# A macaron block on one core: output weights split first in step 7, first output product in step 8, key blocks 3 and 2, later turn of the last batch

## The chip, the cores and the metric

One Trainium2 chip, one of its cores. The metric is the device time of one execution in microseconds (us); the median of three runs is given. The granted clock is the share of TensorE's full speed (2.4 GHz) that the chip allowed: 1.00 is 2.4 GHz, 0.50 is 1.2 GHz.

## What is computed

```python
# x is (4, 1024, 256) float32; 16 heads of 128; 4 experts, each with 256 inner columns
x = x + 0.5 * ffn(layernorm(x))       # tokens dealt in turn to 4 experts: silu(gate) * up, then down
x = x + attention(layernorm(x))       # q, k, v projections, rotary embedding, causal softmax, output projection
x = x + 0.5 * ffn(layernorm(x))
```

## The kernel before

**Split numbers.** Each float32 matrix is held as a high part (`_hi`, type fp32r) and the rest (`_lo`). A product a·b is three matmul passes, hi·hi, hi·lo and lo·hi (`passes`). High parts are written by ScalarE (ACT), low parts by VectorE (DVE) or GpSimd (POOL). Probabilities are turned by matmuls against an identity (L1400, plain float32).

**Three stages in one program.** The first feed-forward stage runs over 4 batches k with 4 experts e (`body(k)` on each engine), then attention over 32 pairs of heads (4 batches of 8 pairs), then the second feed-forward stage. The end of the first stage prepares attention's first pair: at k = 2, e = 0 SyncE (SP) issues `loads` (weights, the rotary table, the normalised and turned input of batch 0); at k = 2, e = 1 DVE scales the first q weights (`QUERY_SCALED`, L1202); at k = 3 TensorE (PE) makes q and k (`fill_ahead`), DVE multiplies with the table (`products`), POOL adds (`rotate`, L1040 and L1041), SP moves half rows within SBUF (`shift`). The stage's normalised result is turned by PE (`turn_out`, L651), split by ACT (`turn_out_hi`, L379) and DVE (`turn_out_lo`, L529) and stored by SP to DRAM (`xnt`), for each batch one batch later. For the last batch two of the four turns stand ahead of attention's first scores and two in its step 0. SP stores each result, waits until it has landed, and loads the next residual into the same place.

**Attention.** A pair n is 16 steps: s = 0 to 7 for the first head, 8 to 15 for the second; step s handles 128 query rows against all keys up to them (causal). The keys of a step are cut into chunks of at most 512 (`chunks`): steps 0 to 3 of a head have one (128 to 512 keys), steps 4 to 7 have two, 512 keys and then 128, 256, 384 or 512. A chunk passes: scores (PE, L1392), maximum (DVE, L1227 and L1235), exp (ACT, L1116), turn (PE, L1400), high part (ACT, L1123), low part (DVE, L1242), context (PE, L1411). In step s, PE works one step ahead on scores: first chunk's scores of s+1, then a projection product for the next pair (`QKV_FILLS`, L1350 and L1359), second chunk's scores of s+1, context, turn of s. At steps 0 and 8 the context of the previous four steps comes after the turn. The output products (PE, L1375) stand in steps 0, 2, 5, 6, 9, 11, 12, 13 (`OUT_FILLS`); number 4 is the first chunk's first, needs the newly split output weights, and stands in step 9 between the scores and the context.

**Order.** Nothing is scheduled at run time. Each engine executes its instructions in the order of its own program and waits on counting semaphores. In steps 6 to 8 POOL's order is: low part of k (L1047), rotation of q block 2 (`q2`), rotation of `q3` (step 7), low part of the output weights `w_lo_o` (L1022, step 7), low part of q of the next pair (step 8), rotation of `k2`. ACT's: high parts of step 6, exps of step 7, high part of k (L1100), exp of step 8, high part of the context, high parts of step 7, `w_hi_o` (L1165). Waits of PE that the change touches:

```python
            if w == 4:
                pe.wait_ge(w_lo_done, W_BEFORE + 4 * n + (1 if kind_of_body == "final" else W_INDEX["o"] + 1))
        ...
        def add_context(n, h, i):
            if i == 0:
                pe.wait_ge(ctx_lo_done, 4 * n + 2 * h + CTX_LO_DONE_CREDIT)
                pe.wait_ge(pt_lo_done, NCHUNK * n + 12 * h + PT_LO_DONE_CREDIT)
```

Of the kernel before, what the change touches and what calls it, by code (L numbers as in the profile page):

```python
# [22 lines left out]
P = 128  # L23
# [52 lines left out]

QUERY_SCALED = (2, 1)
WEIGHT_HI = {(2, 1): 0, (2, 2): 1, (2, 3): 2}  # L80
WEIGHT_LO = {(2, 2): 0, (2, 3): 1, (3, 0): 2}
# [7 lines left out]
def ffn_programs(nc, block, tag, src, dst, gate_up, down, ident, xnt, idn, banks, att):  # L89
# [90 lines left out]
    stored = signal("stored")  # L180
    xnt_stored = signal("xnt_stored")
    sp_own = signal("sp_own")
# [29 lines left out]

    @block.sync
    def _(sp):
# [14 lines left out]

        for k in range(B):  # L230
            for e in range(E):
                n = E * k + e
                if att and k == 2 and e == 0:

                    sp.wait_ge(xn_done, 2 * B)
# [4 lines left out]
                if post and e == out_step(k) + 1 and not is_first(k):  # L240
# [5 lines left out]
                sp.wait_ge(y_added, n + 1)  # L246
                sp.sem_inc(sp_own, 1)
                sp.dma_start(by_token(dst, k)[:, :, e], x_out[:, :, e]).then_inc(stored, 16)
                if not is_last(k):

                    sp.wait_ge(stored, 16 * n + 16)
                    if post:
                        sp.wait_ge(xn_out_done, n + 1)
                    sp.sem_inc(sp_own, 1)
                    load_residual(k + 1, e)
                if att and is_last(k):
                    if e == 1:
                        ahead["second_weights"]()
                    ahead["shift"](0, e)

        sp.wait_ge(stored, 16 * B * E)
# [3 lines left out]
        if post:  # L265

            for j, (kt, c) in enumerate(OUT_BANKS):
                sp.wait_ge(xo_lo_done, 4 * B - 3 + j)
                toks = slice(CH * c, CH * c + CH)
                sp.dma_start(xnt[B - 1, 0][:, kt, toks], f(xo_hi[:, kt, toks])).then_inc(xnt_stored, 16)  # L270
                sp.dma_start(xnt[B - 1, 1][:, kt, toks], f(xo_lo[:, kt, toks])).then_inc(xnt_stored, 16)

    @block.gpsimd
    def _(pool):
# [32 lines left out]
        def body(k):  # L307
            for e in range(E):
                if post and not (is_first(k) and e == 0):
# [7 lines left out]
                if att and is_last(k):  # L317
                    for idx in (2 * e, 2 * e + 1):
                        ahead["rotate"](0, idx)

# [17 lines left out]
    def _(act):  # L338
# [37 lines left out]
        def turn_out_hi(k, js):  # L376
            for j in js:
                act.wait_ge(xo_turned, 4 * k - 3 + j)
                act.activation(xo_part(xo_hi, j), ps_t[j % 2][:, :], ACT.Copy).then_inc(xo_hi_done, 1)  # L379
# [14 lines left out]
        def body(k):  # L394
            for e in range(E):
# [18 lines left out]
                if post and e == out_step(k):  # L414
                    if not is_first(k):
                        turn_out_hi(k, (2, 3))
                    for before in range(e):
                        normalise_out(E * k + before, before)
# [4 lines left out]
                if post and not 0 < e <= out_step(k) and not (is_first(k) and e == 0):  # L423
# [4 lines left out]
                if att and is_last(k) and e == E - 1:  # L428
                    for kind in range(2):
                        ahead["qk_high"](0, 0, kind, 0, None)  # L430

# [18 lines left out]
        if att:  # L450
            for idx in range(2):
                ahead["v_copy"](0, idx)
            for n in range(3, 5):
                ahead["weight_first"](n)
            normalise_out(E * B - 1, E - 1)
            for idx in range(2, 4):
                ahead["v_copy"](0, idx)
            act.wait_ge(xnt_stored, 32 * (B - 1) + XNT_STORED_CREDIT)
            turn_out_hi(B, range(2))

            att["rest"]["act_turn"] = lambda: turn_out_hi(B, range(2, 4))

    @block.vector
    def _(dve):
# [61 lines left out]
        def turn_out_lo(k, js):  # L526
            for j in js:
                dve.wait_ge(xo_hi_done, 4 * k - 3 + j)
                dve.tensor_tensor(xo_part(xo_lo, j), ps_t[j % 2][:, :].rearrange("p (e q) -> p e q", q=P),  # L529
# [24 lines left out]
        def body(k):  # L554
            for e in range(E):
# [14 lines left out]
                if att and is_last(k):  # L570
                    for idx in (2 * e, 2 * e + 1):
                        ahead["products"](0, idx)
# [14 lines left out]
                if post:  # L587
                    result_stats(n, e)
                    if e == out_step(k) and not is_first(k):
# [24 lines left out]
        if att:  # L614
            result_mean_var(E * B - 1, E - 1)
            result_moments(E * B - 1, E - 1)
            ahead["scale_q"](1)
            turn_out_lo(B, range(2))

            att["rest"]["dve_turn"] = lambda: turn_out_lo(B, range(2, 4))  # L620

    @block.tensor
    def _(pe):
# [17 lines left out]
        def turn_out(k, js, freed):  # L641

            pe.wait_ge(xn_out_done, E * k)
            for j in js:
                if j < 2:
# [4 lines left out]
                for e in range(E):  # L650
                    last = pe.transpose(ps_t[j % 2][:, P * e:P * e + P], xn_out[:, c, e, P * kt:P * kt + P], idn[:, :])  # L651
# [32 lines left out]
        def body(k):  # L684
            for e in range(E):
# [12 lines left out]
                if att and is_last(k):  # L698
                    for at in (2 * e, 2 * e + 1):
# [4 lines left out]
                        ahead["fill_ahead"](at)  # L704
                if post and e == out_step(k) and not is_first(k):
# [4 lines left out]
                if post and e == out_step(k) and not is_first(k):  # L710
# [9 lines left out]
        if att:  # L720
            for at in range(8, 12):
                ahead["fill_ahead"](at)
            turn_out(B, range(2), (xo_lo_done, 4 * B - 5))

            att["rest"]["pe_turn"] = lambda: turn_out(B, range(2, 4), None)

    if att:
        att["rest"].update(y_added=y_added, xo_lo_done=xo_lo_done, xnt_stored=xnt_stored, stored=stored, id_in=id_in)


STEPS = 2 * NT


def chunks(s):
# [3 lines left out]
    return [(first + c, c, min(CH, P * (i + 1) - CH * c)) for c in range(i // 4 + 1)]  # L738
# [25 lines left out]
OUT_FILLS = {0: 0, 2: 1, 5: 2, 6: 3, 9: 4, 11: 5, 12: 6, 13: 7}  # L764
# [20 lines left out]
def attention_parts(nc, src, dst, xnt, wq, wk, wv, wo, rope, mask, idn, banks):  # L785
# [33 lines left out]
    pt_hi = [sb("pt_hi0", [P, 4, CH], "sig", 0, F32R), sb("pt_hi1", [P, 8, CH], "xo_hi", 0, F32R)]  # L819
    pt_lo = [sb("pt_lo0", [P, 4, CH], "inner", 0, F32R), sb("pt_lo1", [P, 8, CH], "x_out", 0, F32R)]  # L820
# [82 lines left out]

    def sync_program(sp):
        w_dram = {"q": wq, "k": wk, "v": wv}

        def load_raw(w, pair):
            if w == "o":

                view = wo[bass.ds(pair * 2 * HD, 2 * HD), :].rearrange("(h p) d -> p h d", p=P)  # L910
            else:
                view = w_dram[w][:, bass.ds(pair * 2 * HD, 2 * HD)].rearrange("(k p) n -> p k n", p=P)
            sp.dma_start(raw[w][:, :, :], view).then_inc(raw_in[w], 16)

# [30 lines left out]
        def body(n, b, p, kind, store=True):  # L945
# [4 lines left out]
            def next_raw(w, at):  # L950
# [3 lines left out]
                load_raw(w, (p + at) % PAIRS)  # L954

            if kind == "last":

                if not store:
                    sp.wait_ge(rest["xnt_stored"], 32 * (B + 3) + XNT_STORED_CREDIT)
# [19 lines left out]
        def loads():  # L979
            load_raw("q", 0)  # L980
            load_raw("k", 0)
            load_xt(0, 0)
            sp.dma_start(cs[:, :, :, :], rope).then_inc(rope_in, 16)
            load_raw("v", 0)
            load_xt(0, 1)
            sp.dma_start(msk[:, :], mask).then_inc(const_in, 16)
            load_raw("o", 0)

        def second_weights():
            for n, w in enumerate(W_FIRST[:3]):  # L990
                sp.wait_ge(w_lo_done, n + 1)
                load_raw(w, 1)

        def main():
            for n, w in enumerate(W_FIRST[3:]):
                sp.wait_ge(w_lo_done, 3 + n + 1)
                load_raw(w, 2)
# [18 lines left out]
    def pool_program(pool):  # L1016
# [39 lines left out]
        def body(n, b, kind_of_body):  # L1056
            for s in range(STEPS):
                for j, (step, ahead, h, kind, half) in enumerate(QK_SPLITS):
                    if step == s and not (kind_of_body == "final" and ahead):
                        qk_low(QK_BEFORE + 8 * n + j + 1, h, kind, half)  # L1060
                if s in QKV_FILLS and QKV_FILLS[s][0] != "v" and kind_of_body != "final":
# [5 lines left out]
                for step, w, idx in weights_of(kind_of_body):  # L1067
                    if step == s:
                        used, count = {"v": (v_filled, 4 * n + 4), "o": (out_filled, 8 * n + 4 + OUT_FILLED_CREDIT),
                                       "q": (qk_filled, 8 * n + 14), "k": (qk_filled, 8 * n + 16)}[w]  # L1070
# [14 lines left out]
    def act_program(act):  # L1085
# [22 lines left out]
        def exps(n, s, slot_used=True):  # L1108
# [6 lines left out]
            for ci, c, k in chunks(s):  # L1115
                act.activation(probs[:, s % 2, CH * c:CH * c + k], ps_s[score_bank(ci)][:, 0:k], ACT.Exp,  # L1116
# [3 lines left out]
        def pt_high(n, s, ci, c, k):  # L1120
            i = s % NT
            act.wait_ge(p_turned, NCHUNK * n + ci + 1 + P_TURNED_CREDIT)
            act.activation(pt_hi[i // 4][:, 4 * c:4 * c + k // P, P * (i % 4):P * (i % 4) + P],  # L1123
# [7 lines left out]

        def body(n, b, kind_of_body):
            for s in range(STEPS):
# [4 lines left out]
                m, nxt = (n, s + 1) if s + 1 < STEPS else (n + 1, 0)  # L1138

# [4 lines left out]
                if kind_of_body == "first" and s == 0:  # L1144
                    rest["act_turn"]()
                if kind_of_body == "first" and s == 4:

                    act.wait_ge(rest["xnt_stored"], 32 * (B + 3) + XNT_STORED_CREDIT)
# [6 lines left out]
                for step, w, _ in weights_of(kind_of_body):  # L1155
                    if step == s:
                        if w == "q":
                            act.wait_ge(q_scaled, n + 3)
                        else:
                            act.wait_ge(raw_in[w], 16 * n + {"v": 32, "o": 16, "k": 48}[w])  # L1160

                        used, count = {"v": (v_filled, 4 * n + 4), "o": (out_filled, 8 * n + 4 + OUT_FILLED_CREDIT),
                                       "q": (qk_filled, 8 * n + 14), "k": (qk_filled, 8 * n + 16)}[w]
                        act.wait_ge(used, count)
                        act.activation(weight_view(w_hi[w], w), raw_view(w), ACT.Copy).then_inc(w_hi_done, 1)  # L1165
# [30 lines left out]
        return {"weight_first": weight_first, "v_copy": v_copy, "qk_high": qk_high, "main": main}  # L1196

    def vector_program(dve):
# [39 lines left out]
        def pt_low(n, s, ci, c, k):  # L1238
            i = s % NT
            at = (slice(4 * c, 4 * c + k // P), slice(P * (i % 4), P * (i % 4) + P))  # L1240
# [43 lines left out]
        def body(n, b, kind_of_body):  # L1284
            for s in range(STEPS):
# [13 lines left out]
                if kind_of_body == "first" and s == 0:  # L1299
                    rest["dve_turn"]()  # L1300
                if kind_of_body == "first" and s == 4:

                    dve.wait_ge(rest["stored"], 16 * B * E)
# [24 lines left out]
    def tensor_program(pe):  # L1328
# [50 lines left out]
        def scores(n, s, which):  # L1379
            h, i = divmod(s, NT)  # L1380
            ci, c, k = chunks(s)[which]
# [236 lines left out]
```

## Time and profile before

| | |
|---|---|
| median of 3 runs | 2113.3 us (2111.43 to 2115.1) |
| the profiled execution's own time | 2114.92 us |
| its span, first to last instruction | 2113.0 us |
| mean granted clock | 0.987 |
| PE, PE weight load | 2031.4 us (96%), 1896.4 us (90%) |
| DVE, ACT, POOL | 1640.6 us (78%), 1316.0 us (62%), 1094.7 us (52%) |

The busy share is an average over the three stages. Ends of matmuls are modelled, so the distance between the starts of two groups of matmuls says more than their durations. A time in a row is counted from the span's start.

### The profile page before, as it was taken

Reading aid. Unit: us, or ns where it says so; the run is one execution under the profiler, and the core shown is the slowest. Engines: PE = TensorE matmul, PEld = TensorE weight load, DVE = VectorE, ACT = ScalarE, POOL = GpSimd, SP = SyncE. Lnnn points to the kernel's source line nnn. Section 1 sums busy time; section 2 is a strip of 40 time slices with the busy share of each in tenths; the row PEclk is TensorE's granted clock in tenths of the full one; section 3 lists DMA queues with packets and bytes.
Section 4 is the critical chain, followed back from the end, with each engine's and each line's share of the span. In section 5 each row is a group of like instructions: output and inputs, shape, how many; then the busy total and the mean of one; then the engine's idle time right before and its main releaser. Section 6 shows DMA issues by size and latency. Waiting matters only on the chain. (4 is left out here: it accounts for less than half of the span.)

```text
span 2113.0 us, 47384 instructions
## 1 busy us (share of the span) xinstructions
PE 2031.4 (96%) x14400; PEld 1896.4 (90%) x14400; DVE 1640.6 (78%) x3849; ACT 1316.0 (62%) x3222; POOL 1094.7 (52%) x1072
## 2 busy tenths in 40 slices
PE   6879999999999999999999999999999999999768
PEld 6878999999999999999999999999999999998668
DVE  7767788788777778887887777777878887777675
ACT  5656666666666666666666666666666666666453
POOL 4465555555455455555554555455555555554143
PEclk9989999999999999999999999999999999999979
DMA  5562111111212111111321111112231111111053
GB/s 183 197 214 76 51 50 45 43 44 42 84 52 72 45 50 50 50 45 47 84 69 53 50 39 40 50 50 69 69 85 42 45 37 50 46 34 50 21 192 109
DMA packets 106393, 143.81 MB, mean 68 GB/s; under 512 B 10608, under 2 KB 71536, under 8 KB 105456
## 3 DMA queue, kind: packets, MB, share of 16 engines
q1 hardware_dynamic: 104624, 137.01, 22.9%
q10 hardware_dynamic: 1728, 6.29, 0.9%
q8 instruction: 21, 0.34, 0.1%
q14 instruction: 20, 0.16, 0.0%
HBM read 71.96 MB, written 20.97 MB: 44 GB/s over the span
## 5 line engine op out<-in xcount | busy, mean ns | idle before, releaser
L1116 ACT ACTIVATE probs<-ps_s,neg_max 128x512 f32<-128x512 f32 (+3 forms) x768 | 442.7, 585 | 242.6 <-DVE neg_max L1235 242.5
L1123 ACT ACTIVATE pt_hi<-ps_s 128x512 fp32r<-128x512 f32 (+3 forms) x768 | 349.3, 493 | 356.1 <-PE ps_s L1400 355.8
L1047 POOL TENSOR_TENSOR qk_lo<-qk_raw,qk_hi 128x512 fp32r<-128x512 f32 x256 | 327.6, 1291 | 457.1 <-ACT qk_hi L1100 456.9
L1242 DVE TENSOR_TENSOR pt_lo<-ps_s,pt_hi 128x512 fp32r<-128x512 f32 (+3 forms) x768 | 402.8, 552 | 205.6 <-ACT pt_hi L1123 199.9
L1400 PE MATMUL ps_s<-idn,probs 128*128 128x128 f32 x2304 | 338.7, 274 | 2.5 <-ACT probs L1116 2.4
L1392 PE MATMUL ps_s<-qk_hi 128*128 128x512 f32 (+3 forms) x768 | 283.8, 370 | 4.9 <-DVEq L1314 2.5
L1400 PEld LDWEIGHTS ps_s<-idn,probs 128*128 128x128 f32 x2304 | 266.2, 140 | 16.9 <-ACT probs L1116 4.1
L1411 PE MATMUL ps_c<-pt_hi,v_hi 128*128 128x512 f32 (+3 forms) x768 | 268.8, 350 | 11.7 <-DVE pt_lo L1242 11.7
L1392 PE MATMUL ps_s<-qk_lo,qk_hi 128*128 128x512 f32 (+3 forms) x768 | 267.6, 348 | 0.0
L1411 PE MATMUL ps_c<-pt_hi,v_lo 128*128 128x512 f32 (+3 forms) x768 | 266.0, 346 | 0.0
L1411 PE MATMUL ps_c<-pt_lo,v_hi 128*128 128x512 f32 (+3 forms) x768 | 265.8, 346 | 0.0
L1392 PE MATMUL ps_s<-qk_hi,qk_lo 128*128 128x512 f32 (+3 forms) x768 | 265.6, 346 | 0.0
L1053 POOL TENSOR_TENSOR v_lo<-v_raw,v_hi 128x1024 fp32r<-128x1024 f32 x64 | 153.6, 2400 | 153.2 <-ACT v_hi L1106 153.2
L1268 DVE SCALAR_TENSOR_TENSOR x<-ps_f,rden,x 128x256 f32<-128x256 f32 x512 | 222.1, 475 | 7.9 <-PE ps_f L1375 7.8
L1216 DVE TENSOR_TENSOR prod_a<-ps_f,cs 128x512 f32<-128x512 f32 x252 | 173.1, 687 | 33.8 <-PE ps_f L1359 29.3
L1040 POOL TENSOR_TENSOR qk_raw<-prod_a 128x256 f32<-128x256 f32 x256 | 189.7, 741 | 15.0 <-DMA qk_raw<-rot 8.1
L1235 DVE CUSTOM_DVE_ANT_0 ps_s<-ps_s,msk,neg_part 128x128 f32<-128x128 f32 (+3 forms) x256 | 141.6, 553 | 66.4 <-PE ps_s L1392 59.9
L1041 POOL TENSOR_TENSOR rot<-prod_b 128x256 f32<-128x256 f32 x256 | 190.1, 742 | 0.0
L1411 PEld LDWEIGHTS ps_c<-pt_hi,v_hi 128*128 128x128 f32 x768 | 145.3, 189 | 31.2 <-DVE pt_lo L1242 15.7
L1227 DVE TENSOR_REDUCE neg_part<-ps_s 128x1 f32<-128x512 f32 x256 | 172.7, 675 | 0.0
L1217 DVE TENSOR_TENSOR prod_b<-ps_f,cs 128x512 f32<-128x512 f32 x252 | 171.3, 680 | 0.0
L1375 PE MATMUL ps_f<-w_hi_o,ctx_hi 128*128 128x256 f32 x512 | 160.3, 313 | 4.0 <-DVE ctx_lo L1247 2.7
(134 smaller groups left out, 5700.4 us busy)
## 6 DMA issues: line engine op xcount, KB each, us to landing
qk_raw<-rot SPq DMA_DIRECT2D x256, 128.0 KB, 2.3
qk_raw<-qk_raw SPq DMA_DIRECT2D x128, 128.0 KB, 2.2
raw_q<-in_L_attn_Wq_dram SPq DMA_DIRECT2D x34, 256.0 KB, 2.6
raw_k<-in_L_attn_Wk_dram SPq DMA_DIRECT2D x34, 256.0 KB, 2.5
raw_v<-in_L_attn_Wv_dram SPq DMA_DIRECT2D x33, 256.0 KB, 2.8
raw_o<-in_L_attn_Wo_dram SPq DMA_DIRECT2D x32, 256.0 KB, 2.8
x<-x SPq DMA_DIRECT2D x16, 512.0 KB, 4.0
ffn_gu_raw<-_L_ffn_gate_up_proj_dram SPq DMA_DIRECT2D x8, 512.0 KB, 7.4
```

What stands on the lines that cost most here:

```text
L1040: pool.tensor_tensor(qk_raw[:, kind, 0, cols], prod_a[:, idx % 2, 0], prod_a[:, idx % 2, 1], ALU.subtract)
L1041: pool.tensor_tensor(rot2[:, g % 2, 256 * (t % 2):256 * (t % 2) + 256], prod_b[:, idx % 2, 0], prod_b[:, idx % 2, 1], ALU.add).then_inc(ro ...
L1047: pool.tensor_tensor(qk_lo[:, kind, h, toks], qk_raw[:, kind, h, toks], f(qk_hi[:, kind, h, toks]), ALU.subtract).then_inc(qk_lo_done, 1)
L1116: act.activation(probs[:, s % 2, CH * c:CH * c + k], ps_s[score_bank(ci)][:, 0:k], ACT.Exp, bias=neg_max[:, s % 4:s % 4 + 1], scale=-1.0 i ...
L1123: act.activation(pt_hi[i // 4][:, 4 * c:4 * c + k // P, P * (i % 4):P * (i % 4) + P], ps_s[score_bank(ci)][:, 0:k].rearrange("p (j q) -> p ...
L1216: dve.tensor_tensor(prod_a[:, idx % 2], pair, cs[:, t], ALU.mult)
L1227: dve.tensor_reduce(neg_part[:, s % 2:s % 2 + 1], own, AX.X, ALU.max, negate=True).then_inc(part_done, 1)
L1242: dve.tensor_tensor(pt_lo[i // 4][:, at[0], at[1]], ps_s[score_bank(ci)][:, 0:k].rearrange("p (j q) -> p j q", q=P), f(pt_hi[i // 4][:, at ...
L1268: last = dve.scalar_tensor_tensor(out=x[:, t], in0=fill_bank("o", w, n, final)[:, D * u:D * u + D], scalar=rden[:, h, t:t + 1], in1=x[:, t ...
L1392: last = pe.matmul(ps_s[score_bank(ci)][:, 0:k], q, kk, start=j == 0, stop=j == 2)
L1400: last = pe.transpose(ps_s[score_bank(ci)][:, P * j:P * j + P], probs[:, s % 2, CH * c + P * j:CH * c + P * j + P], idn[:, :])
L1411: last = pe.matmul(ps_c[:, first:], a, b, start=j == 0 and m == 0, stop=j == final and m == 2)
```

## The change

In every pair: ACT and POOL split the output weights first in step 7 (on POOL after the low part of k and the rotation of `q2`, which are step 6, and ahead of the rotation of `q3`); output product 4 moves from step 9 to step 8, between the turn and the context; in step 4 of each head the two chunks are 384 and 256 keys in place of 512 and 128; context of the second chunk waits at i = 0 for all but the last chunk's low part and at i = 2 for the last.

Around the start: the first weights are loaded from ACT's queue at k = 1, e = 3, and the q weights are scaled at (2, 2), with the splits that follow a step later each; SP stores a result without waiting for it and loads the residual one step later; the turn of the third batch is spread over (3, 2) and (3, 3); the last batch is turned wholly in attention's steps 0 and 1, in banks of its own, and stored in halves.

```diff
-QUERY_SCALED = (2, 1)
+FIRST_LOADS = (1, 3)
+QUERY_SCALED = (2, 2)
...
+        def store(n, k, e):
+            sp.wait_ge(y_added, n + 1)
+            sp.sem_inc(sp_own, 1)
+            sp.dma_start(by_token(dst, k)[:, :, e], x_out[:, :, e]).then_inc(stored[e % 2], 16)
+
+        def next_residual(n, k, e):
+            sp.wait_ge(stored[e % 2], 16 * (n // 2) + 16)
+            if post:
+                sp.wait_ge(xn_out_done, n + 1)
+            sp.sem_inc(sp_own, 1)
+            load_residual(k + 1, e)
...
-                if not is_last(k):
-
-                    sp.wait_ge(stored, 16 * n + 16)
...
+                store(n, k, e)
+                if n and not (is_last(k) and e):
+                    next_residual(n - 1, (n - 1) // E, (n - 1) % E)
...
+                if att and (k, e) == FIRST_LOADS:
+
+                    act.wait_ge(xn_done, 2 * B)
+                    act.sem_inc(act_own, 1)
+                    ahead["loads"]()
...
-            turn_out(B, range(2), (xo_lo_done, 4 * B - 5))
-
-            att["rest"]["pe_turn"] = lambda: turn_out(B, range(2, 4), None)
+
+            att["rest"]["pe_turn"] = lambda kt: turn_out(B, (2 * kt, 2 * kt + 1), (xo_lo_done, 4 * B - 4))
...
+def first_block(s, c):
+
+    return 3 if s % NT == 4 and c == 1 else 4 * c
...
-    return [(first + c, c, min(CH, P * (i + 1) - CH * c)) for c in range(i // 4 + 1)]
+    return [(first + c, c, min(P * (i + 1), P * first_block(s, c + 1)) - P * first_block(s, c)) for c in range(i // 4 + 1)]
...
-OUT_FILLS = {0: 0, 2: 1, 5: 2, 6: 3, 9: 4, 11: 5, 12: 6, 13: 7}
+OUT_FILLS = {0: 0, 2: 1, 5: 2, 6: 3, 8: 4, 11: 5, 12: 6, 13: 7}
...
                         qk_low(QK_BEFORE + 8 * n + j + 1, h, kind, half)
+                for step, w, idx in weights_of(kind_of_body):
+                    if step == s and w == "o":
+                        weight_lo(w, W_BEFORE + 4 * n + idx + 1, out_filled, 8 * n + 4 + OUT_FILLED_CREDIT)
                 if s in QKV_FILLS and QKV_FILLS[s][0] != "v" and kind_of_body != "final":
                     rotate(n + 1, QK_ORDER.index(QKV_FILLS[s]))
...
+                for step, w, _ in weights_of(kind_of_body):
+                    if step == s and w == "o":
+                        weight_high(n, w, out_filled, 8 * n + 4 + OUT_FILLED_CREDIT)
 
                 if len(chunks(nxt)) == 1 and not ends(s, kind_of_body):
                     exps(m, nxt)
...
+        def loads():
+            for w in "qkvo":
+                load_raw(act, w, 0)
...
                 pe.wait_ge(ctx_lo_done, 4 * n + 2 * h + CTX_LO_DONE_CREDIT)
+                pe.wait_ge(pt_lo_done, NCHUNK * n + 12 * h - 1 + PT_LO_DONE_CREDIT)
+            if i == 2:
+
                 pe.wait_ge(pt_lo_done, NCHUNK * n + 12 * h + PT_LO_DONE_CREDIT)
```

## Rows read from the trace of the kernel before

**Rows 1.** Windows: length, then busy us (instructions) of PE, PEld, DVE, ACT, POOL; granted clock; DMA.

```profile
1000.00:1500.00 500.00, 497.41 (x3523) 463.77 (x3522) 397.34 (x923) 320.88 (x813) 268.11 (x257) 1.00 0.21 57
...
154.00:160.00 6.00, 4.58 (x35) 3.93 (x34) 4.29 (x11) 4.61 (x10) 5.43 (x5) 1.00 0.93 246
```

**Rows 2.** Timeline of PE, steps 8 and 9 of one pair: start, us, instruction, idle before.

```profile
1046.02 0.27 PE L1400 MATMUL ps_s<-idn,probs 128*128 128x128 f32 x1
1046.58 0.50 PE L1411 MATMUL ps_c<-pt_hi,v_hi 128*128 128x512 f32 x1 [0.29 <-DVE pt_lo L1242]
...
1048.80 0.38 PE L1375 MATMUL ps_f<-w_hi_o,ctx_hi 128*128 128x256 f32 x1
...
1049.61 0.40 PE L1411 MATMUL ps_c<-pt_hi,v_hi 128*128 128x512 f32 x1
```

**Rows 3.** Timeline of POOL in the same steps.

```profile
1043.34 1.28 POOL L1047 TENSOR_TENSOR qk_lo<-qk_raw,qk_hi 128x512 fp32r<-128x512 f32 x1 [1.23 <-ACT qk_hi L1100]
1044.58 0.75 POOL L1040 TENSOR_TENSOR qk_raw<-prod_a 128x256 f32<-128x256 f32 x1
...
1045.97 0.74 POOL L1040 TENSOR_TENSOR qk_raw<-prod_a 128x256 f32<-128x256 f32 x1
...
1047.35 1.32 POOL L1022 TENSOR_TENSOR w_lo_o<-raw_o,w_hi_o 128x512 fp32r<-128x512 f32 x1
```

**Rows 4.** Timeline of ACT ahead of it.

```profile
1040.42 0.98 ACT L1123 ACTIVATE pt_hi<-ps_s 128x512 fp32r<-128x512 f32 x2 [0.79 <-PE ps_s L1400]
...
1042.61 0.64 ACT L1100 ACTIVATE qk_hi<-qk_raw 128x512 fp32r<-128x512 f32 x1
```

**Rows 5.** Timeline of PE, steps 0 and 1, product 0 ahead of the context.

```profile
1017.50 0.36 PE L1375 MATMUL ps_f<-w_hi_o,ctx_hi 128*128 128x256 f32 x1
...
1019.69 0.33 PE L1392 MATMUL ps_s<-qk_hi 128*128 128x384 f32 x1
...
1020.21 0.40 PE L1411 MATMUL ps_c<-pt_hi,v_hi 128*128 128x512 f32 x1
```

**Rows 6.** Timeline of PE, widths 512, 128 and 256 of the scores.

```profile
1003.07 0.28 PE L1392 MATMUL ps_s<-qk_hi 128*128 128x256 f32 x1
...
1003.43 0.71 PE L1400 MATMUL ps_s<-idn,probs 128*128 128x128 f32 x5
...
1026.20 0.40 PE L1392 MATMUL ps_s<-qk_hi 128*128 128x512 f32 x1
...
1026.90 0.28 PE L1359 MATMUL ps_f<-xt_hi,w_hi_k 128*128 128x256 f32 x1
...
1028.33 0.22 PE L1392 MATMUL ps_s<-qk_hi 128*128 128x128 f32 x1
...
1029.02 0.23 PE L1411 MATMUL ps_c<-pt_hi,v_hi 128*128 128x128 f32 x1
```

**Rows 7.** Timeline of PE and DVE in batches 1 and 2 of the first stage; SP's issue.

```profile
57.30 1.03 PE L651 MATMUL ps_s<-idn,ffn_xn_out 128*128 128x128 f32 x8
...
64.70 1.03 PE L638 MATMUL ps_s<-idn,ffn_xn 128*128 128x128 f32 x8
...
80.25 1.04 PE L651 MATMUL ps_s<-idn,ffn_xn_out 128*128 128x128 f32 x8
...
94.38 1.03 PE L638 MATMUL ps_s<-idn,ffn_xn 128*128 128x128 f32 x8
...
83.70 0.38 SPq L913 DMA_DIRECT2D raw_q<-in_L_attn_Wq_dram  x1
...
87.26 0.43 DVE L1202 TENSOR_SCALAR raw_q<-raw_q 128x512 f32<-128x512 f32 x1 [6.55 <-DMA raw_q<-in_L_attn_Wq_dram]
```

**Rows 8.** Timeline of POOL and PE at the end of the first stage.

```profile
134.64 0.72 POOL L1040 TENSOR_TENSOR qk_raw<-prod_a 128x256 f32<-128x256 f32 x1 [4.06 <-DMA qk_raw<-rot]
...
142.04 1.10 PE L651 MATMUL ps_s<-idn,ffn_xn_out 128*128 128x128 f32 x8 [1.80 <-ACT ffn_xn_out L366]
...
145.61 0.45 PE L1392 MATMUL ps_s<-qk_hi 128*128 128x128 f32 x1 [2.47 <-DVEq L1314]
```

More of the change, by code:

```diff
@@ L179, in ffn_programs @@
     xn_out_done = signal("xn_out_done")
-    stored = signal("stored")
+    stored = [signal(f"stored{parity}") for parity in range(2)]
     xnt_stored = signal("xnt_stored")
+    xnt_half = [signal(f"xnt_half{kt}") for kt in range(KT)]
     sp_own = signal("sp_own")
@@ L265, in _ @@
         if post:
[L267 to L271, printed above, removed]
+            for kt in range(KT):
+                store_turned(B - 1, kt, 4 * B - 2 + 2 * kt)
     @block.gpsimd
@@ L308, in body @@
             for e in range(E):
-                if post and not (is_first(k) and e == 0):
+                late = att and is_last(k) and e == E - 1
+                if post and not (is_first(k) and e == 0) and not late:
                     root_out(E * k + e - 1, (e - 1) % E)
@@ L319, in body @@
                         ahead["rotate"](0, idx)
+                if late:
+                    root_out(E * k + e - 1, (e - 1) % E)
         for c in range(NCH):
@@ L414, in body @@
                 if post and e == out_step(k):
-                    if not is_first(k):
+                    if not is_first(k) and not is_last(k):
                         turn_out_hi(k, (2, 3))
-                    for before in range(e):
-                        normalise_out(E * k + before, before)
+                    if not is_last(k):
+                        normalise_out(E * k, 0)
                 if e == 2 and k + 2 < B:
@@ L1143, in body @@
                     ctx_high(n, s // 4)
-                if kind_of_body == "first" and s == 0:
-                    rest["act_turn"]()
+                if kind_of_body == "first" and s < KT:
+                    rest["act_turn"](s)
                 if kind_of_body == "first" and s == 4:
-                    act.wait_ge(rest["xnt_stored"], 32 * (B + 3) + XNT_STORED_CREDIT)
+                    for parity in range(2):
+                        act.wait_ge(rest["stored"][parity], 8 * B * E)
                 for ci, c, k in chunks(s):
@@ L1155, in body @@
                 for step, w, _ in weights_of(kind_of_body):
[L1156 to L1165, printed above, removed]
+                    if step == s and w != "o":
+                        weight_high(n, w, *{"v": (v_filled, 4 * n + 4), "q": (qk_filled, 8 * n + 14),
+                                            "k": (qk_filled, 8 * n + 16)}[w])
                 for step, ahead, h, kind, half in QK_SPLITS:
@@ L1298, in body @@
                     ctx_low(n, s // 4)
-                if kind_of_body == "first" and s == 0:
-                    rest["dve_turn"]()
+                if kind_of_body == "first" and s < KT:
+                    rest["dve_turn"](s)
                 if kind_of_body == "first" and s == 4:
-                    dve.wait_ge(rest["stored"], 16 * B * E)
+                    for kt in range(KT):
+                        dve.wait_ge(rest["xnt_half"][kt], 64)
                 for work in chunks(s):
```

148 lines of the change are left out of this document (84 added, 64 removed).

## The prediction

> **What bounds the kernel now.** I read the windows first. In a stretch of 500 us in attention PE is busy for 497.4 at the full clock, DVE for 397, ACT for 321 and POOL for 268 [rows 1]. So in attention PE sets the time, and a PE wait in a pair is paid 32 times. I then followed PE through one pair by the starts of its groups and looked for places where a group starts later than the work before it asks for. There are two. In step 8 one transpose starts at 1046.02; the same lone transpose costs 0.03 where nothing waits, but the context starts at 1046.58, held by DVE's low part of step 7. In step 9 the output product starts at 1048.80 [rows 2], though its work ahead is done some 0.2 us sooner: POOL's `w_lo_o` runs from 1047.35 for 1.32, to 1048.67 [rows 3], and PE starts 0.13 later. In steps 0 and 1, where the product already stands ahead of the context, the stretch has neither wait [rows 5].
>
> The first stage is different: PE stands idle there. In batch 1 the stretch from the outgoing turn to the next incoming one takes 64.70 - 57.30 = 7.40 us, in batch 2 94.38 - 80.25 = 14.13, and DVE's row inside it waited 6.55 us for the first q weights, which SP issued at 83.70 [rows 7]. At the stage's end POOL's rotation waits 4.06 us for a moved half row, and PE waits 1.80 and 2.47 around the last batch's turn [rows 8].
>
> **Steps 8 and 9, per pair.** After the change the order is turn, product 4, context, scores, next context, as in steps 0 and 1, where product to next context takes 1020.21 - 1017.50 = 2.71 [rows 5]. Without a wait PE would ask for the product at 1046.05 and be at the context of step 9 at 1048.76, against 1049.61 [rows 2]: a gain of 0.85. But the product needs `w_lo_o`, and the change moves that past one rotation only. POOL's queue ahead of it is the low part of k (1043.34, after waiting 1.23 for ACT) and `q2`'s two adds (1044.58). `w_lo_o` takes the place of `q3`'s, at 1045.97 [rows 3], and ends at 1045.97 + 1.32 = 1047.29; with the same 0.13 PE starts at 1047.42, 1.37 late. The next context is then at 1047.42 + 2.71 = 1050.13, which is 0.52 later than before. This chain doesn't shrink when PE waits: POOL starts after ACT's 1042.61 to 1043.25, and that ACT stretch runs on without a gap from 1040.42, where ACT had waited for PE's own turn of step 6 [rows 4]. `w_hi_o` isn't the problem: it has ACT's free time after 1043.25. Relaxing the wait at i = 0 gives nothing more, as DVE's low parts, for which PE waited until 1046.58, are long there by then. `q3`'s rotation goes 1.32 later, and SP's `shift` behind it too, with the reload of the output weights behind that; the rows show no reader of it before step 15. So +0.52 in 31 pairs = +16.1. In the final pair POOL has no rotations, so the weights are there and the 0.85 is gained: -0.85. Bounds for the 0.52: with no lag between POOL and PE 0.39; if the 0.29 that DVE cost PE at the context [rows 2] came on top, 0.81.
>
> **Step 4's chunks, per head.** 512 columns of scores cost 1026.90 - 1026.20 = 0.70 [rows 6] and 384 cost 1020.21 - 1019.69 = 0.52 [rows 5]: -0.18. The 128-column scores and the 256-column context behind them take 1029.02 - 1028.33 = 0.69; 256 columns take 1003.43 - 1003.07 = 0.36 [rows 6], so the same pair becomes 0.72: +0.03. Together -0.15, in 64 heads -9.6. A pass of 128 columns saves so little because it is nearly as long as one of 256; the sum is bounded by -0.18 x 64 = -11.5 and by 0. The five transposes of step 4 and the elements of ACT and DVE stay the same.
>
> By the Trainium skill ("TensorE: Matmul & The Clock Gate", section "Back-to-back issue gap") an isolated matmul's gap is N / 2.4 + 2.5 ns. That is linear in the columns, and 384 + 256 would come out like 512 + 128, 272 ns a pass each: the 9.6 would be nothing and the time 9.6 us longer than my sum. The same section says that in a stream both the load and the matmul set the spacing, which is what 0.36 for 256 against 0.70 for 512 leaves room for.
>
> **Batch 2 of the first stage.** ACT issues the loads at k = 1, e = 3, so before the stretch that begins at 80.25, where SP's issue came at 83.70; SP no longer blocks on a stored result. The stretch should fall to batch 1's: -6.73. Four weight loads at ACT, 0.38 each as on SP [rows 7], put ACT back by about 1.6 ahead of the next sigmoid; half of that, 0.8, I let through to PE, as its next product needs the inner result. -5.9; bounds -6.7 and -3.
>
> **End of the first stage.** SP's earlier stores let the half rows be moved in time, so the 4.06 of POOL's wait goes. The last batch's turn, 145.61 - 142.04 = 3.57 ahead of the first scores [rows 8], goes from there and comes back in steps 0 and 1: PE's second group of 8 and one more round of ACT and DVE on two banks, for which I take 2.0 of the 3.57. -4.06 - 3.57 + 2.0 = -5.6; bounds -9 (nothing comes back, and more of POOL's lateness goes) and 0 (all comes back as waits of steps 1 to 4, the stores of 1 MB that DVE must wait for in step 4 among them).
>
> **The sum.** +16.1 - 0.85 - 9.6 - 5.9 - 5.6 = -5.85. The profiled execution took 2114.9, so 2109.1; it lies 1.6 above the runs' median, 2113.3, and against that the forecast is 2107.4. The likeliest case's own range is 2100 to 2114.
>
> **Rivals.**
> - *The output weights are in time* (0.06). Then 0.85 is gained in all 32 pairs: -27.2 - 9.6 - 11.5 = -48, 2065. It needs `w_lo_o` to end 1.37 us sooner than POOL's queue lets it. It would show as PE at L1375 starting right behind the lone transpose.
> - *The transfers themselves set the start* (0.10). The same bytes must land; the wait for the q weights would come back as one for the rotary table or the turned input at k = 3. Against it: the load landed about 3.5 us after its issue, so the issue was late, not the transfer [rows 7]. Price: all of the 11.5. The sum is then +5.65, 2119.0, slower; it decides once less than half of the 11.5 arrives.
> - *The wait in step 8 is longer still* (0.08), as when a rotation there also waits for a moved half row. Each 0.1 us costs 3.1; with 0.2 more it is 2113.6.
> - *The clock falls after that wait* (0.03). Each us of work done at half the clock costs one more; with three of them in each of 31 pairs the time is 2200. Against it: a window of 6 us with 1.4 us of PE idle was granted 1.00 [rows 1].
> - *The columns alone count in step 4* (0.03). If a pass cost its columns at 0.70 for 512, the 128-column scores would cost 0.18, not their share of 0.69, and the new cut nothing less: 2117.0. [Rows 6] speak against it: 128-column scores and a 256-column context together cost nearly twice one 256-column group. The Trainium skill's page on TensorE, named above, states such a line.
>
> **How the numbers follow.** The likeliest case has 0.70. A difference under 0.2%, 4.2 us, can hardly be told from none here. Of the 0.70, 0.50 lies below 2109.1 and 0.20 within 0.2%. With the first rival faster is 0.56; the others add 0.10 to the same (for 0.30) and 0.14 to slower. The range 2099 to 2118 leaves out the first rival, the clock, part of the second, and the tails of the likeliest. It takes in the bounds of the start (from -9 to -3 for its parts) and 0.1 us a pair either way for step 8.
>
> **What would show it.** In attention: `w_lo_o` directly behind `q2`'s adds on POOL; PE idle about 1.4 us ahead of L1375 in step 8, with POOL L1022 as its releaser; no wait on DVE's low part at the context of step 8; scores of 384 and 256 in step 4; a pair 0.2 us longer than before. In the first stage: no wait of DVE for the q weights, batch 2's stretch near 8 us, first scores near 132 in place of 145.61. I am wrong if a pair becomes shorter, or if attention's first steps take back what the first stage gained.

## The result, and the profile after

The changed kernel takes 2109.9 us (median of 20 runs, 2105.2 to 2111.9) against 2113.2 us (20 runs, 2109.9 to 2116.6) for the kernel before: a ratio of 0.9984, 95% interval [0.9977, 0.9991]. That is 3.3 us faster, 0.16%: on the faster side, but within the 0.2% that the prediction took as the line. It is inside the range of 2099 to 2118; the forecast of 2107.4 was 2.5 too low. The profiled execution took 2110.18 us, its span 2108.3 at a mean granted clock of 0.990.

The page of the changed kernel, its costliest group of output products and the engines' totals (line, engine, operation, busy us, mean ns, then idle time ahead of it and what ended it):

```profile
PE 2011.2 (95%) x14400; PEld 1894.4 (90%) x14400; DVE 1651.4 (78%) x3849; ACT 1313.9 (62%) x3222; POOL 1095.4 (52%) x1072
...
L1426 PE MATMUL ps_f<-w_hi_o,ctx_hi 128*128 128x256 f32 x512 | 161.2, 315 | 38.5 <-POOL w_lo_o L1060 32.6
```

The kernel before shows no such wait. What it lost ahead of the product of step 9 is too short for the list of PE's waits, which over 30 steady pairs has 0.3 a pair for DVE alone. First the kernel before, from 186 to 1925 us, then the changed one, from 175 to 1921 us (total, times, longest):

```profile
PE ps_c L1411 <- DVE pt_lo L1242: 8.7, 30, 0.3
```

```profile
PE ps_f L1426 <- POOL w_lo_o L1060: 32.6, 30, 1.1
PE ps_f L1410 <- DMA xt_lo<-xnt: 0.2, 1, 0.2
```

**Steps 8 and 9.** Timeline of PE in the changed kernel, the rows that answer to [rows 2], and of POOL and ACT, which answer to [rows 3, 4]:

```profile
1037.93 0.27 PE L1452 MATMUL ps_s<-idn,probs 128*128 128x128 f32 x1
1039.29 0.38 PE L1426 MATMUL ps_f<-w_hi_o,ctx_hi 128*128 128x256 f32 x1 [1.08 <-POOL w_lo_o L1060]
...
1040.10 0.39 PE L1463 MATMUL ps_c<-pt_hi,v_hi 128*128 128x512 f32 x1
...
1035.26 1.28 POOL L1085 TENSOR_TENSOR qk_lo<-qk_raw,qk_hi 128x512 fp32r<-128x512 f32 x1 [1.22 <-ACT qk_hi L1141]
1036.50 0.73 POOL L1078 TENSOR_TENSOR qk_raw<-prod_a 128x256 f32<-128x256 f32 x1
1037.20 0.73 POOL L1079 TENSOR_TENSOR rot<-prod_b 128x256 f32<-128x256 f32 x1
1037.90 1.26 POOL L1060 TENSOR_TENSOR w_lo_o<-raw_o,w_hi_o 128x512 fp32r<-128x512 f32 x1
...
1035.05 0.65 ACT L1179 ACTIVATE w_hi_o<-raw_o 128x512 fp32r<-128x512 f32 x1
```

The lone transpose starts at 1037.93 and the product at 1039.29, 1.36 later; where nothing waits it is 0.03 later. POOL's `w_lo_o` ends at 1037.90 + 1.26 = 1039.16, and PE starts 0.13 behind it. The high part on ACT has long been done. The context follows without a wait. PE's idle printed in brackets is 1.08, since a transpose's modelled end lies 0.27 behind its start; distances between starts say more.

**Step 4.** Timeline of PE, scores of 384 and 256 columns and what follows each, in place of 512 and 128 [rows 6]:

```profile
1018.27 0.34 PE L1444 MATMUL ps_s<-qk_hi 128*128 128x384 f32 x1
...
1018.80 0.28 PE L1410 MATMUL ps_f<-xt_hi,w_hi_k 128*128 128x256 f32 x1
...
1020.23 0.28 PE L1444 MATMUL ps_s<-qk_hi 128*128 128x256 f32 x1
...
1020.59 0.28 PE L1463 MATMUL ps_c<-pt_hi,v_hi 128*128 128x256 f32 x1
...
1020.95 0.22 PE L1463 MATMUL ps_c<-pt_hi,v_hi 128*128 128x128 f32 x1
```

384 columns take 0.53, the 256-column pair 0.72, just as worked out ahead (0.52 and 0.72).

**Batch 2** answers to [rows 7]: outgoing turn to next incoming one, 87.40 - 80.08 = 7.32 in place of 14.13, and DVE's scaling of the q weights has no wait. Then PE from the first scores on [rows 8]:

```profile
80.08 1.04 PE L687 MATMUL ps_s<-idn,ffn_xn_out 128*128 128x128 f32 x8
...
87.40 0.82 PE L672 MATMUL ps_s<-idn,ffn_xn 128*128 128x128 f32 x6
...
88.86 0.42 DVE L1252 TENSOR_SCALAR raw_q<-raw_q 128x512 f32<-128x512 f32 x1
...
129.71 0.22 PE L1444 MATMUL ps_s<-qk_hi 128*128 128x128 f32 x1
...
132.07 0.39 PE L1444 MATMUL ps_s<-qk_hi 128*128 128x256 f32 x1 [1.91 <-ACT v_raw L1130]
...
138.54 0.63 PE L687 MATMUL ps_s<-idn,ffn_xn_out 128*128 128x128 f32 x4 [1.36 <-DVE ffn_xo_lo L561]
...
146.24 0.55 PE L1410 MATMUL ps_f<-xt_hi,w_hi_k 128*128 128x256 f32 x1 [2.93 <-DVE prod_b L1267]
```

First scores come at 129.71, in place of 145.61. Then waits of 1.91, 1.36 and 2.93 follow, where the kernel before had 0.92 and 1.39 behind its first scores. What holds `prod_b` until 146.09 is in DVE's rows: the second half of the last turn stands ahead of it.

```profile
141.85 1.10 DVE L561 TENSOR_TENSOR ffn_xo_lo<-ps_s,ffn_xo_hi 128x512 fp32r<-128x512 f32 x1 [1.73 <-ACT ffn_xo_hi L401]
142.86 1.09 DVE L561 TENSOR_TENSOR ffn_xo_lo<-ps_c,ffn_xo_hi 128x512 fp32r<-128x512 f32 x1
...
145.41 0.68 DVE L1267 TENSOR_TENSOR prod_b<-ps_f,cs 128x512 f32<-128x512 f32 x1
```

**A ledger.** I cut both traces at three events: the first scores, the first fill of v in the second pair (186.11 before), and the one 30 pairs on (1924.83 before). In the changed kernel the latter two stand at

```profile
175.65 0.29 PE L1401 MATMUL ps_f<-w_hi_v,xt_hi 128*128 128x256 f32 x1
...
1920.46 0.29 PE L1401 MATMUL ps_f<-w_hi_v,xt_hi 128*128 128x256 f32 x1
```

| stretch | before | after | measured | forecast |
|---|---|---|---|---|
| to the first scores | 145.61 | 129.71 | -15.90 | -13.5 (-5.9 - 4.06 - 3.57) |
| first pair's rest | 40.50 | 45.94 | +5.44 | +2.2 (2.0 + 0.52 - 0.30) |
| 30 pairs | 1738.72 | 1744.81 | +6.09 | +6.6 (0.22 each) |
| last pair to the end | 188.17 | 187.84 | -0.33 | -1.15 |
| span | 2113.0 | 2108.3 | -4.7 | -5.85 |

**The granted clock.** Neither the forecast nor the ledger has a term for it, and it differs ahead of attention. Windows from batch 2's incoming turn to the first scores, of the kernel before and of the changed one (length, busy us of each engine, granted clock, DMA):

```profile
94.38:145.61 51.23, 42.16 (x323) 40.87 (x321) 33.84 (x81) 24.85 (x42) 32.64 (x42) 0.92 0.65 219
...
87.40:129.71 42.31, 38.77 (x315) 37.40 (x313) 33.15 (x81) 21.10 (x36) 30.13 (x39) 1.00 0.62 203
```

A stretch at a granted clock of 0.50 is called a half-clock stretch below. The kernel before had them from 123.38 to 126.79, from 137.03 to 140.44 and from 143.86 to 150.69; the changed one first from 132.57 to 135.98, then from 146.23 to 149.64. The window became 8.92 shorter where 7.63 was forecast, and no run separates what the clock gave from what the waits gave. Such stretches also differ between executions of the same instructions: the kernel with the new chunks alone, whose first stage is that of the kernel before, lacks the one at 123.38 and goes from that turn (93.75) to the first scores (144.05) in 50.30, 0.93 less. So outside the 30 steady pairs a row of the ledger is good to 1 or 2 us only.

### The profile page after: what moved, and what is told of

Same layout as the page of the kernel before. It is cut to its first block and busy times, and to the rows that moved or that the text cites. A ratio compares the mean times of both kernels' runs of the same rounds, so it can differ in the third digit from the quotient of the medians.

```text
span 2108.3 us, 47387 instructions
## 1 busy us (share of the span) xinstructions
PE 2011.2 (95%) x14400; PEld 1894.4 (90%) x14400; DVE 1651.4 (78%) x3849; ACT 1313.9 (62%) x3222; POOL 1095.4 (52%) x1072
## 5 line engine op out<-in xcount | busy, mean ns | idle before, releaser
L1463 PE MATMUL ps_c<-pt_hi,v_hi 128*128 128x512 f32 (+3 forms) x768 | 263.2, 343 | 0.0
L1444 PE MATMUL ps_s<-qk_lo,qk_hi 128*128 128x512 f32 (+3 forms) x768 | 262.5, 342 | 0.0
L1285 DVE CUSTOM_DVE_ANT_0 ps_s<-ps_s,msk,neg_part 128x256 f32<-128x256 f32 (+2 forms) x256 | 150.6, 588 | 67.4 <-PE ps_s L1444 60.9
L1277 DVE TENSOR_REDUCE neg_part<-ps_s 128x1 f32<-128x512 f32 (+1 forms) x256 | 165.8, 648 | 1.1
L1463 PEld LDWEIGHTS ps_c<-pt_hi,v_lo 128*128 128x128 f32 x768 | 145.4, 189 | 17.4
```

Source lines behind the costliest of these rows:

```text
L1444: last = pe.matmul(ps_s[score_bank(ci)][:, 0:k], q, kk, start=j == 0, stop=j == 2)
L1463: last = pe.matmul(ps_c[:, first:], a, b, start=j == 0 and m == 0, stop=j == final and m == 2)
```

## The experiments

Each was timed beside the kernel before; 0.1% is 2.1 us. A "pair" is the median distance between those fills of v (before 57.94, changed 58.15).

**The parts one by one.** The start alone: step 4, the context waits and the output part are as before.

```
-    return 3 if s % NT == 4 and c == 1 else 4 * c
+    return 4 * c
...
-OUT_FILLS = {..., 8: 4, ...}      # and w_hi_o, w_lo_o back at the end of step 7
+OUT_FILLS = {..., 9: 4, ...}
```

> The changed kernel with only its first-stage parts: the chunks of step 4, the context waits and steps 7 to 9 are as before. My theory: the first scores come near 130 in place of 145.6, attention's first steps take about 5.7 us of that back by new waits, and a pair stays at 57.93. So about 10.2 us faster, 2103.0, ratio 0.9952. Rival, the first stage's gain is worth little because the transfers or the moved turn take it back: within 3 us of before, 2110 to 2113.

Measured: 2104.8 against 2113.4, ratio 0.9958 [0.9945, 0.9972]; a pair of 57.95; first scores at 130.72; 45.09 us from there to the second pair's v fill, in place of 40.50. So up to the first scores 14.9 us are gained and 4.6 come back; the span is 10.0 shorter. My theory holds; the rival falls.

The chunks alone, on the kernel before:

```
+def first_block(s, c):
+    return 3 if s % NT == 4 and c == 1 else 4 * c
...
```

> The kernel before with the new chunks of step 4 alone (384 and 256 columns in place of 512 and 128). My theory: 0.15 us in each of 64 heads, 9.6 us faster, 2103.7, ratio 0.9955, a pair of 57.63. Rival, cost follows the columns alone: no change, a pair of 57.93. Rival, the smaller first chunk shifts ACT's and DVE's work and a wait appears at the context of step 5 or the scores of step 5: less than 5 us faster.

Measured: 2103.7, ratio 0.9958 [0.9944, 0.9971], a pair of 57.68. 9.8 us faster where 9.6 was said. In the traces 8.1 of it lie in the 30 steady pairs (1738.72 becomes 1730.60, 0.27 a pair where 0.30 was forecast); the rest isn't in the pairs, and half-clock stretches outside them differ too. "Cost follows the columns" falls.

Everything but the output part (`OUT_FILLS` and both splits as before):

> The changed kernel without the output part: product 4 stays in step 9 and both output weight splits are late in step 7, with the new first stage, chunks and context waits. My theory: the output part costs about 0.53 to 0.6 us in 31 pairs, so this is about 16 to 18 us faster than the changed kernel and a pair takes 57.55 to 57.65 in place of 58.16: about 2093, ratio to before 0.9905. Rival, the new chunks are what makes a pair longer: then a pair stays near 58.1 and the time near 2109.

Measured: 2094.6, ratio 0.9909 [0.9894, 0.9924], a pair of 57.67. So the output part costs the changed kernel 15 to 16 us; the prediction had +16.1 - 0.85.

**Is it POOL's order?** One line on POOL, so that `w_lo_o` comes ahead of `q2`'s rotation:

```
                 for step, w, idx in weights_of(kind_of_body):
-                    if step == s and w == "o":
+                    if step == s + 1 and w == "o":
                         weight_lo(w, ...)
```

> The changed kernel with one move more on POOL: the low part of the output weights ahead of the rotation of step 6, directly behind the low part of k. My theory: the low part then ends 1.4 us sooner, PE's 1.33 us of idle ahead of product 4 in step 8 goes in 31 pairs, and the rotations that go 1.4 later have room: a pair of 56.8, 41 us faster than the changed kernel, 2069, ratio 0.979. Rival, the late rotation takes its place as the wait (the fill of k in step 8 or the one of step 10 waits for DVE's products, and those for the rotation): 0 to 20 us faster than the changed kernel, 2090 to 2110. Rival, the high part on ACT is late as well: the wait shrinks by half only, 2090.

Measured: 2065.2, ratio 0.9775 [0.9761, 0.9788], a pair of 56.80: 45 us faster than the changed kernel, the fastest version here that computes the whole result. Timeline of this kernel, POOL and PE around step 8, and its window of 500 us:

```profile
1012.75 1.29 POOL L1085 TENSOR_TENSOR qk_lo<-qk_raw,qk_hi 128x512 fp32r<-128x512 f32 x1 [1.22 <-ACT qk_hi L1141]
1013.98 1.31 POOL L1060 TENSOR_TENSOR w_lo_o<-raw_o,w_hi_o 128x512 fp32r<-128x512 f32 x1
1015.24 0.75 POOL L1078 TENSOR_TENSOR qk_raw<-prod_a 128x256 f32<-128x256 f32 x1
...
1015.42 0.27 PE L1452 MATMUL ps_s<-idn,probs 128*128 128x128 f32 x1
1015.45 0.36 PE L1426 MATMUL ps_f<-w_hi_o,ctx_hi 128*128 128x256 f32 x1
...
1000.00:1500.00 500.00, 500.00 (x3599) 473.09 (x3598) 404.33 (x940) 326.27 (x831) 272.73 (x264) 1.00 0.21 56
```

`w_lo_o` ends at 1015.29, 0.13 ahead of the transpose; the product starts 0.03 behind it, and PE is busy for 500.00 of 500 us. The rotations, 1.3 later, hold up nobody. Of the 45 us, 40.7 lie in the 30 steady pairs (1704.12 in place of 1744.81) and 3.7 ahead of them (the second pair's v fill comes at 171.97 in place of 175.65). Of those 3.7, 1.35 is the first pair's own wait in step 8, so the move itself is worth some 42; in the rest this kernel was granted 0.50 once in that stretch (from 137.40 to 140.81), the changed one twice.

**The other way.** Product 4 in step 8, both splits late as before:

> The changed kernel with the first chunk's first output product in step 8, but both splits of the output weights late in step 7, as before. My theory: POOL's queue alone sets when the product can start, so with the low part behind one rotation more it starts 1.38 us later than in the changed kernel: PE waits 2.7 in place of 1.33, a pair of 59.5, and 31 x 1.38 = 43 us slower than the changed kernel, 2153. Rival, the rest of POOL's queue moves with PE and the extra shows only in part: 2120 to 2140. Rival, the clock falls after a wait of 2.7 us: over 2170.

Measured: 2192.0, ratio 1.0368 [1.0351, 1.0386]. Two things at once. PE's wait is what I worked out, 1020.77 - 1018.04 = 2.73, and 6 of the 31 distances between v fills are 59.5. But 24 are 61.05. Timeline of PE and a window in one of those:

```profile
1018.04 0.27 PE L1447 MATMUL ps_s<-idn,probs 128*128 128x128 f32 x1
1020.77 0.38 PE L1421 MATMUL ps_f<-w_hi_o,ctx_hi 128*128 128x256 f32 x1 [2.46 <-POOL w_lo_o L1060]
...
1022.05 0.62 PE L1458 MATMUL ps_c<-pt_hi,v_lo 128*128 128x512 f32 x1
...
1022.04:1025.46 3.42, 3.42 (x10) 2.95 (x9) 1.77 (x5) 0.00 (x0) 1.21 (x2) 0.50 0.43 115
```

From 1022.04 to 1025.46 the granted clock is 0.50, that is 1.2 GHz in place of 2.4, though PE has no gap in it; it had idled 2.46 us just before. Each such stretch costs the pair 1.55 us, 24 of them 37, and 2192 - 37 = 2155 is my 2153. The prediction's clock rival had priced such a stretch at 3 us a pair, so its 2200 was too high a price for 31 of them. The changed kernel, with 1.36 us of wait in each pair, shows none in its steady pairs. So the prediction's clock rival is a real mechanism of this kernel, and between these two runs it is the size of the wait in step 8 that decides; no run has a wait between 1.36 and 2.73.

**The context wait.** On the kernel before, the relaxed waits alone:

```
+                pe.wait_ge(pt_lo_done, NCHUNK * n + 12 * h - 1 + PT_LO_DONE_CREDIT)
+            if i == 2:
                 pe.wait_ge(pt_lo_done, NCHUNK * n + 12 * h + PT_LO_DONE_CREDIT)
```

> The kernel before with the relaxed context waits alone (at the first context of step 8 PE waits for the first low part of step 7, and for the second one two steps on). My theory: the context of step 8 starts about 0.5 us earlier, and the output product of step 9 then waits the same 0.5 us for the low part of the output weights, which still ends at 1048.67 in the pair shown: no change, 2113. Rival, the two waits are independent: 0.5 us in 32 pairs, 16 us faster, 2097.

Timeline of PE in that kernel:

```profile
1047.09 0.34 PE L1392 MATMUL ps_s<-qk_hi,qk_lo 128*128 128x384 f32 x1
1048.03 0.38 PE L1375 MATMUL ps_f<-w_hi_o,ctx_hi 128*128 128x256 f32 x1 [0.60 <-POOL w_lo_o L1022]
```

In the mean over pairs the 0.56 at the lone transpose becomes 0.03, and the gap ahead of the product in step 9 grows from 0.37 to 0.94: the wait moved on to POOL's weights, and a pair stays at 57.95. As expected. The time is 2110.9 against 2114.2, ratio 0.9984 [0.9975, 0.9993]; that 0.16% isn't in the pairs, and I can't place it.

And with the split first, the old context wait:

> The kernel with the split first (the low part of the output weights ahead of the rotation of step 6), but with the context wait of before at the first context of steps 0 and 8. My theory: since output product 4 now takes 0.80 us ahead of that context, DVE's low parts of step 7 are long there, so the relaxed wait is worth nothing: a pair of 56.80 and 2065. Rival, the relaxed wait is part of the gain: a pair of 56.9 to 57.1, 2068 to 2075.

Measured: 2066.1, a pair of 56.81. The relaxed wait is worth nothing there either: once the product stands ahead of the context, DVE is in time.

**What comes back in the first steps.** The turn of the last batch left out, on the kernel with the split first:

> The kernel with the split first (low part of the output weights ahead of the rotation of step 6), with the turn of the last batch left out on PE, ACT and DVE, so that the last batch's turned rows are not made. My theory: the turn is what attention's first steps pay for, so first scores to the first context of step 5 falls from 23.3 to about 17.5 to 18.5 us, and the time from 2065.2 to about 2060. Rival, the first steps wait for something else (the copies of v, the rotated halves), and the turn is hidden in it: under 1.5 us faster.

Measured: 2061.3 against 2065.2. From first scores to the second pair's v fill 38.09 in place of 42.50, so the turn costs 4.4 there. The wait for `prod_b` falls from 1.7 to 0.7; the 1.9 for `v_raw` stays.

Its second half one step later (`s in (0, 2)` for `s < KT`), and all of it ahead of the first scores:

> The kernel with the split first, with the second half of the last turn in step 2 in place of step 1. My theory: the wait of 1.4 us in which PE's second turn waits for DVE's low half of the first goes, but ACT's and DVE's 4.4 us of work on the turn is the same and falls nearer to step 3's: 0 to 2 us faster than 2065.2. Rival, the spacing is what costs: 3 to 4 us faster. Rival, it lands on step 3's products and is 1 to 3 us slower.

> The kernel with the split first, with both halves of the last batch's turn ahead of the first scores in place of in steps 0 and 1. My theory: PE, ACT and DVE do it one after the other with nothing beside it, so the first scores come about 7 us later, while the first steps save only the 3 to 4 us that leaving the turn out saved: 2 to 4 us slower than 2065.2. Rival, it makes no difference where the turn stands, as DVE and ACT bound both places: within 1 us.

Measured: 2066.3 and 2068.5 against 2065.2. The later half changes nothing that can be told; the turn ahead of the scores is some 3 us slower, its first scores at 138.15 in place of 129.47. So neither other place is better than that of the changed kernel, and what it pays is mostly the work itself.

**The start's loads.** On the kernel before, the four weight loads issued by ACT at the end of batch 1, and nothing else:

```
+                if att and (k, e) == (1, 3):
+                    act.wait_ge(xn_done, 2 * B)
+                    ahead["loads"]()          # q, k, v, o
...
-            load_raw("q", 0)                      # and k, v, o, in SP's loads()
```

> The kernel before with the first four weight loads issued by ACT at the end of batch 1 alone. My theory: DVE's wait of 6.55 us for the first q weights goes, batch 2's stretch falls from 14.1 to about 7.4 us, and most of it reaches the end: 6.5 us faster, 2106.8, ratio 0.9969. Rival, the end of the first stage waits for the moved half rows by SP's queue whatever comes before it, and takes half back: 3 us faster, 2110. Rival, the transfers set the start: no change.

Measured: 2109.9, ratio 0.9984 [0.9975, 0.9993], first scores at 142.29. My theory was too high and the first rival's size is right, but not its reason. Timeline of SP and ACT in this kernel:

```profile
70.57 0.40 SPq L244 DMA_DIRECT2D xnt<-ffn_xo_hi  x1
71.02 0.42 SPq L245 DMA_DIRECT2D xnt<-ffn_xo_lo  x1
...
73.35 0.39 ACTq L917 DMA_DIRECT2D raw_q<-in_L_attn_Wq_dram  x1
73.77 1.27 ACTq L917 DMA_DIRECT2D raw_k<-in_L_attn_Wk_dram  x1
...
75.08 1.32 ACTq L917 DMA_DIRECT2D raw_v<-in_L_attn_Wv_dram  x1
76.43 1.50 ACTq L917 DMA_DIRECT2D raw_o<-in_L_attn_Wo_dram  x1
78.03 0.60 ACT L385 ACTIVATE ffn_sig<-ps_s 128x512 f32<-128x512 f32 x1 [3.66 <-issue]
```

The issues come 2 to 6 us after SP's of the 2 MB of turned rows (70.57 and 71.02); from 73 to 75 the DMA engines are busy throughout and move 426 GB/s. The issues take 0.39, 1.27, 1.32 and 1.50 us. They hold ACT's sigmoid for 3.7, and PE then waits 2.6 in batch 1. In the changed kernel SP stores those rows at 64.4, 8 us ahead, the DMA engines move 265 and 185 GB/s in the same two microseconds (busy shares 0.80 and 0.97), and ACT's four issues take 0.39, 0.52, 0.53 and 0.51. That the stores are the cause is argued from this difference; no run moves them alone. Early loads alone give back 2.9 of the 6.8 they win in batch 2.

The loads issued by SP, on the kernel with the split first:

```
+                    sp.wait_ge(xn_done, 2 * B)
...
-                if att and (k, e) == FIRST_LOADS:
-
-                    act.wait_ge(xn_done, 2 * B)
-                    act.sem_inc(act_own, 1)
-                    ahead["loads"]()
...
+            for w in "qkvo":
+                load_raw(sp, w, 0)
             sp.dma_start(cs[:, :, :, :], rope)
```

> The kernel with the split first, with the first four weight loads issued by SP ahead of the rotary table's, in place of by ACT at the end of batch 1. My theory: it is the new order of SP's queue that removes DVE's wait for the first q weights, since SP comes to that place at 74.2 us now in place of 83.7; the engine that issues the loads matters little. The stretch of batch 2 stays near 7.3 us, first scores within 1 us of 129.5, time within 2 us of 2065.2. Rival, without ACT's early issue the q weights are late again and the stretch is 9 us or more: 2067 to 2072.

Measured: 2065.7 against 2065.2; batch 2's stretch is 87.58 - 80.27 = 7.31, first scores at 129.86, `raw_q` issued at 74.97. So with SP's new order it makes no difference which engine issues the loads. The Trainium skill ("DMA: Bandwidth & Descriptors", section "Issuing engines are not separate DMA queues") says that issuing from several engines saves only sequencer time; these runs agree, and show that the saved time can be another engine's loss.

## Why the prediction came out as it did

- **Steps 8 and 9 held in the 30 steady pairs.** Wait 1.36 - 0.03 = 1.33, forecast 1.37; releaser `w_lo_o`; lag 0.13; no wait on DVE's low part; product to context (with scores between) unchanged. The output part costs 15 to 16 us, forecast 15.25. Moving one instruction on POOL removes the wait, as the first rival's condition asked, and gives 2065.2, where that rival said 2065.
- **Step 4 held:** 0.27 a pair against 0.30 (-9.8 alone against -9.6, of which 8.1 are in the 30 steady pairs), and the two widths to 0.01 us. The rival by columns goes against the measurement. So does the linear rule that the Trainium skill ("TensorE: Matmul & The Clock Gate", section "Back-to-back issue gap") gives for an isolated matmul, if it is carried over to this stream. Passes of 128 columns start 0.06, 0.11 and 0.11 apart, 256 0.12, 384 0.175, 512 0.23: above 128 it is linear, and the gain lies in the short pass alone.
- **Batch 2 was a little better:** -6.8 against -5.9. The term for ACT's issues, 0.8, was too large; down to the next product PE lost about 0.3. It could as well have been 2.9, had SP's store not moved: the prediction priced an issue at 0.38, and three of the four took 1.27 to 1.50 in the run with the loads alone.
- **The end of the first stage was mis-sized in both its parts.** From batch 2's incoming turn to the second pair's v fill the kernel before takes 186.11 - 94.38 = 91.73, the start alone 175.81 - 88.46 = 87.35: the term measures 4.4 where 5.6 was forecast, inside its bounds of 0 and 9 (in the changed kernel 3.5). Up to the first scores 9.0 went where 7.6 was said; "2.0 comes back" was 4.6. One wait explains part of both. It is the 1.80 of [rows 8]: ACT's normalised rows wait for POOL (3.58 at 140.90 before, 1.84 at 129.96 in the changed kernel), and its copy of v stands behind them. The kernel before paid it ahead of the first scores, the changed one pays it as 1.91 behind them, and leaving the turn out doesn't remove it. The rest that comes back is the turn's round on ACT and DVE, copies and subtractions of 1.1 us each, which delays the first steps' own work: around its second half the gaps are 1.70 and 3.26, where the kernel before had 1.19 and 1.78 around its one. How much of the 9.0 is the clock is open.
- **The final pair was wrong, and the ledger hides it.** "POOL has no rotations, so the weights are there and the 0.85 is gained" failed. Timeline of PE, POOL and DVE at step 8 of the final pair, changed kernel:

```profile
1963.31 0.33 PE L1452 MATMUL ps_s<-idn,probs 128*128 128x128 f32 x1 [0.37 <-ACT probs L1157]
1965.07 0.36 PE L1426 MATMUL ps_f<-w_hi_o,ctx_hi 128*128 128x256 f32 x1 [1.43 <-DVE ctx_lo L1297]
...
1962.46 1.27 POOL L1085 TENSOR_TENSOR qk_lo<-qk_raw,qk_hi 128x512 fp32r<-128x512 f32 x1 [0.56 <-ACT qk_hi L1141]
1963.69 1.27 POOL L1060 TENSOR_TENSOR w_lo_o<-raw_o,w_hi_o 128x512 fp32r<-128x512 f32 x1
...
1963.77 0.69 DVE L1297 TENSOR_TENSOR ctx_lo<-ps_c,ctx_hi 128x512 fp32r<-128x512 f32 x1 [1.39 <-ACT ctx_hi L1171]
```

  The product starts 1.76 behind the transpose, later than in a steady pair. The profile names `ctx_lo`, but that ends at 1964.46; `w_lo_o` ends at 1964.96, 0.11 ahead of PE, which is POOL's lag again. There is no rotation ahead of it, but a low part of q or k that waited for ACT. From the last v fill to the output product of step 11 the kernel without the output part takes 54.37 and the changed one 54.62, each with one half-clock stretch of the same length inside, so the output part costs some 0.25 there where -0.85 was forecast. That is most of the 0.8 missing in the ledger's last row. Behind the pair the executions differ anyway: five kernels with the split first and the same instructions there take 186.1 to 189.5 from the last v fill to the end.
- **The closeness of the total is partly luck.** By the medians the gain is 3.3, by the profiled executions 4.7, and the forecast's 5.85 lies 1.15 off the latter. But up to the first scores 2.4 more was gained than forecast, and 3.2 more came back in the first pair; these two misses cancel.

## What to carry to other kernels

When a consumer is moved ahead, look at the queue of the engine that makes its operand and move the producer past everything that isn't urgent: here one move on an engine that is idle half of the time was worth 45 us, the whole change without it 3. Relaxing a wait is worth nothing while the next one ends at a fixed time. And price a DMA issue from a stretch in which the queues are as full as they will be at its new place.

## What the runs showed of the hardware

- ACT's issues of four 256 KB loads took 0.39 to 0.53 us when SP had issued its 2 MB of stores 8 us before the first. When it had done so 2.3 to 3 us before the first, that one took 0.39 and the three after it 1.27 to 1.50.
- With 2.46 us of PE idle in each pair, 24 of the 30 steady pairs held a stretch at a granted clock of 0.50, in the one shown 1.27 us after PE had resumed; with 1.08 us of idle, none of 30 did.
